# A fused transformer kernel: the next pair's rows are turned ahead of an expert pair's first layer, and the second bias is added by VectorE from a table

## The chip, the cores and the metric

The kernel runs on one core of a Trainium2 chip. Four compute engines work side by side, each with a queue of its own: TensorE (PE: matmuls and transposes into PSUM; PEld is its loading of weights), VectorE (DVE), ScalarE (ACT) and GpSimd (POOL). SyncE (SP) issues DMAs, and GpSimd issues the indirect ones. Engines wait for one another on semaphores. The metric is the device time of one execution in microseconds; lower is better.

## The reference

The input x is 4 x 512 tokens of 256 values. Six sublayers follow one another, each of a layer norm and a residual: a mixture of experts, rotary attention, the same mixture again, a gated FFN with a Hadamard transform, attention by random features, and the same FFN again. The change lies in the two mixtures alone:

```python
logits = x @ gate_w.T + gate_b
top_vals, top_idx = jax.lax.top_k(logits, 2)
routing = softmax(top_vals)
for e in range(8):
    h = x @ w1[e].T + b1[e]                       # 512 wide
    x_glu, x_lin = h[:, 0::2], h[:, 1::2]
    y = x_glu * sigmoid(1.702 * x_glu) * (x_lin + 1.0)
    ye = y @ w2[e].T + b2[e]                      # 256 wide
    out = out + ye * sum(routing * (top_idx == e))
```

## The kernel before, in words

`experts_stage` is called twice, as stage 0 and stage 1 (`which`). Each call has four parts: normalise, gate and choose (in stage 1 the norm was made before); sort the 4096 choices into blocks; run the blocks through the experts; add the results to x. Every matmul with real numbers is split: a value is kept as a high part (rounded) and a low part (the rest), and three products, high by high, low by high and high by low, stand for one.

**Blocks and pairs.** The choices are sorted by expert into NB = 40 blocks of 128 rows, each with one owner, the expert whose weights it uses; `owner_i` holds the owners as integers, and `owner_row` holds, on the rows of the bias tables, a one where a block's owner stands. Two blocks make a pair, so there are PAIRS = 20. The weights of all 8 experts lie in SBUF as `w[0]` (high) and `w[1]` (low).

**One pair j goes through these steps.** Gather: GpSimd fetches the 128 rows of each of its two blocks by an indirect DMA (L627) into one of AHEAD = 3 buffers. Turn: four transposes on TensorE (`turn`, L713) into one of two PSUM banks. ScalarE rounds the high part (`high_x`, L838), VectorE subtracts for the low part (`low_x`, L1047). First layer on TensorE (`first`): for each block one matmul 128x512 that spreads the first bias (L724, a one-hot row by a bias table) and six of 128x512 (L729); the weights' address comes from a register that is loaded with the block's owner (L707). ScalarE takes the sigmoid (L844), VectorE the gate and the product (L1055, L1062). TensorE turns the result (`turn_y`, L739), ScalarE and VectorE split it again (`high_y` L850, `low_y` L1067). Second layer on TensorE (`second`): for each block one matmul 128x256 for the second bias (L750, in the same way as the first) and six of 128x256 (L755). ScalarE copies the 128x512 result out of PSUM (`out`, L856) into `made`, and GpSimd scatters it by two indirect DMAs (L633) to `made_dram`.

**The order is written out by hand.** Each engine has its own loop over j in range(PAIRS + 2) with the pairs skewed. Ahead of TensorE's loop stand `turn(0)` and `turn(1)`; inside it the order is `first(j)`, `turn(j + 1)`, `turn_y(j - 1)`, `second(j - 2)`. ScalarE's is `high_x(j + 1)`, `sigmoid(j)`, `high_y(j - 1)`, `out(j - 2)`; VectorE's is `low_x(j + 1)`, `gate(j)`, `product(j)`, `low_y(j - 1)`. GpSimd's is `gather(j + 3)`, `scatter(j - 2)`. A step waits for what it reads and for the buffer that it writes: `second(j)` waits for `low_y(j)` and for `out(j - 1)`, `gather(j)` for `turn(j - 3)`, `scatter(j)` for `out(j)`, `out(j)` for `scatter(j - 2)`. `gated` and `y` have two buffers each. In the first four or five iterations ScalarE and VectorE also split a later stage's weights (`high_later` L860, `low_later` L1073), which SP loads one at a time into `later` (L577) once the owners are known.

**Ahead of the loop** the second bias is prepared: SP loads `b2` twice into rows of a cleared tile `b2_src`, ScalarE rounds it (L798), and VectorE makes `b2_row` (L938). In stage 1 the weights arrive shortly before the loop; TensorE makes filler matmuls (`spin`, L341) while it waits, and SP's last transfers ahead of `later` are the routes, stored and loaded back (L568, L570).

Of the kernel before, what the change touches and what calls it, by code (L numbers as in the profile page):

```python
# [6 lines left out]
ALU = mybir.AluOpType  # L7
# [395 lines left out]
def experts_stage(nc, g, ins, which, x_dram, f):  # L403


    with ExitStack() as ctx:  # L406
# [11 lines left out]
        top_atf = sb("top_atf", [P, TILES, 2])  # L418
        margin = sb("margin", [P, TILES])
# [9 lines left out]
        b2_row = sb("b2_row", [P, D], F32R)  # L429
# [3 lines left out]
        units = Region(nc, ctx, f"{tag}_units", 20480)  # L433
        b1_src = units("b1_src", [P, 2 * IC, P])
        b1_hi = units("b1_hi", [P, 2 * IC * P], F32R)
        b2_src = units("b2_src", [P, D])
        b2_hi = units("b2_hi", [P, D], F32R)
        units.again()
        sig = units("sig", [P, 2, IC, P])
        y = units("y", [P, 2, 2, IC, P])  # L440
# [24 lines left out]
        index_f = narrow("index_f", [P, 6, NB])  # L465
        narrow.again()
        xb = [narrow(f"xb{q}", [P, 2, 2, KC, P], F32R) for q in range(2)]
        gated = narrow("gated", [P, 2, 2, IC, P])
# [58 lines left out]
        def _(sp):  # L527
# [13 lines left out]
            def biases():  # L541
                sp.wait_ge(zeroed, 1)
                for r in (0, LO_ROW):
                    sp.dma_start(b2_src[r:r + E, :], ins["b2"]).then_inc(b2_here, 16)
                sp.dma_start(b1_all[:, :, :], ins["moe"].rearrange("e p n -> p e n")[:, :, REC_W1 + REC_W2:REC]) \
                    .then_inc(b1_here, 16)
# [12 lines left out]
            else:  # L559
# [5 lines left out]
                for e in range(E - LOADED, E):  # L565
# [5 lines left out]
                             .rearrange("r (p a) -> p r a", a=TILES)).then_inc(route_here, 16)  # L571
            sp.wait_ge(owner_done, 1)
# [31 lines left out]
        def _(pool):  # L604
            if which == 0:
                constants(nc, pool, g, pool_const)
            nc.gpsimd.memset(b1_src[:, :, :], 0.0)
            nc.gpsimd.memset(b2_src[:, :], 0.0).then_inc(zeroed, 1)
# [38 lines left out]
        def _(pe):  # L647
# [55 lines left out]
            pe.wait_ge(b_row, 2)  # L703
# [29 lines left out]
            def turn_y(j):  # L733
# [3 lines left out]
                for i in range(2):  # L737
                    for c in range(IC):
                        last = nc.tensor.transpose(Y_BANK[:, (i * IC + c) * P:(i * IC + c + 1) * P],  # L739
                                                   y[:, j % 2, i, c, :], g.ident[:, :])  # L740
                last.then_inc(y_turned, 1)

            def second(j):
# [4 lines left out]
                for i in range(2):  # L748
                    n = 2 * j + i
                    nc.tensor.matmul(O_BANK[:, i * D:(i + 1) * D], owner_row[:, n:n + 1].to_broadcast([P, P]),  # L750
                                     b2_row[:, :], start=(i == 0), stop=False, skip_group_check=True)
                    for c in range(IC):
                        weight = lambda q: w[q][:, bass.ds(mine[i], 1), REC_W1 + c * D:REC_W1 + (c + 1) * D]
                        for a, q in ((0, 0), (1, 0), (0, 1)):
                            last = nc.tensor.matmul(O_BANK[:, i * D:(i + 1) * D], yb[a][:, j % 2, i, c, :], weight(q),  # L755
                                                    start=False, stop=(c == IC - 1 and q == 1), skip_group_check=True)
# [3 lines left out]
            for j in range(PAIRS + 2):  # L760
                if j < PAIRS:
                    first(j)
                if 1 <= j < PAIRS - 1:
                    turn(j + 1)
# [20 lines left out]
        def _(act):  # L785
# [10 lines left out]
            def high_biases():  # L796
                act.wait_ge(b2_here, 32)
# [1999 lines left out]
```

## Time and profile before

| | before |
|---|---|
| runs, us | 1160.54, 1165.39, 1166.55 (median 1165.39) |
| profiled execution, us | 1163.04, span 1161.3 |
| mean granted TensorE clock | 0.924 |
| busy share of the span | PE 90%, PEld 73%, DVE 63%, ACT 39%, POOL 37% |
| instructions | 18292 |

The profiled execution is one run; its span goes from the first to the last instruction, and the whole is 1.7 us longer. Busy shares are means over stages with different limits, so what a change in one stage is worth must be read from that stage. A matmul's duration in a row includes its way through the array, while the next one starts before it ends: how long a matmul keeps the array is read from the distance between starts. In rows "[3.79 <-DVE moe_narrow_xb L1047]" says that the engine had idled for 3.79 us, and what ended it; "issue" is a wait for nothing that the profile shows, "remote" a semaphore whose release came from no event that the profile ties to it.

### The profile page before, as it was taken

The page shows a single profiled execution, that of the slowest core. Times are in us where ns is not written, and L with a number is a line of the kernel's source. Part 1 is how long each engine was busy: PE and PEld are TensorE (multiplying, and loading weights), DVE is VectorE, ACT ScalarE, POOL GpSimd, SP SyncE. Part 2 cuts the span into 40 slices and gives each one's busy share as a digit, 9 for nine tenths or more (in the row PEclk, how much of TensorE's full clock was granted, in tenths as well). Part 3 has the DMA queues.
Part 4 walks back from the last instruction along what each step waited for, and adds up shares of the span by engine and source line. Part 5 has one row for each costly group of instructions (what it writes and reads, how often), then busy time and mean ns, then how long its engine had stood idle before and what let it go on. Part 6 is the DMA issues. An engine that isn't in the chain of part 4 may idle for free. (4 is left out here: it accounts for less than half of the span.)

```text
span 1161.3 us, 18292 instructions
## 1 busy us (share of the span) xinstructions
PE 1040.3 (90%) x6327; PEld 853.1 (73%) x6327; DVE 732.3 (63%) x1755; ACT 448.4 (39%) x768; POOL 431.4 (37%) x473
## 2 busy tenths in 40 slices
PE   4898988579999998988989898999988998899997
PEld 3777877565666665567877787888877987788886
DVE  7934433598788886748444335766657987555653
ACT  4323323136575754524333231233335544232222
POOL 3045554236373731213455540000109998300000
PEclk8689999779899997996989898999998999999999
DMA  9024331500000010019452215000010030000000
GB/s 333 33 77 133 128 100 64 171 1 2 2 2 19 2 38 19 21 54 350 147 174 80 73 59 183 1 1 1 1 73 1 1 73 1 1 1 19 19 19 19
DMA packets 39339, 72.49 MB, mean 62 GB/s; under 512 B 10642, under 2 KB 28114, under 8 KB 38996
## 3 DMA queue, kind: packets, MB, share of 16 engines
q1 hardware_dynamic: 29460, 48.25, 12.4%
q0 software_dynamic: 7680, 20.98, 5.6%
q10 hardware_dynamic: 2112, 2.10, 0.5%
q8 instruction: 55, 0.90, 0.3%
q14 instruction: 32, 0.26, 0.1%
HBM read 47.04 MB, written 24.13 MB: 61 GB/s over the span
## 5 line engine op out<-in xcount | busy, mean ns | idle before, releaser
L2155 PE MATMUL ps<-xt,w 128*128 128x512 f32 x768 | 191.3, 399 | 4.1 <-PEq L406 2.7
L2155 PEld LDWEIGHTS ps<-xt,w 128*128 128x128 f32 x768 | 142.4, 191 | 33.7 <-DVE xt L161 4.6
L1835 DVE CUSTOM_DVE_ANT_0 ps<-ps,att_mask 128x128 f32<-128x128 f32 (+3 forms) x256 | 119.2, 517 | 27.8 <-PE ps L1384 27.8
L729 PE MATMUL ps<-moe_w,moe_narrow_xb 128*128 x480 | 133.5, 416 | 0.0
L633 POOL DMA_INDIRECT made_rows<-moe_units_made,moe_index x80 | 79.9, 999 | 105.8 <-ACT moe_units_made L856 89.2
L2249 DVE TENSOR_TENSOR had_gated<-ps,had_sig 128x512 f32<-128x512 f32 x64 | 44.3, 692 | 109.1 <-ACT had_sig L2208 109.1
L729 PEld LDWEIGHTS ps<-moe_w,moe_narrow_xb 128*128 128x128 f32 x480 | 96.5, 201 | 21.7
L1047 DVE TENSOR_TENSOR moe_narrow_xb<-ps,moe_narrow_xb 128x512 fp32r<-128x512 f32 x40 | 27.6, 691 | 134.3 <-ACT moe_narrow_xb L838 91.6
L127 POOL TENSOR_TENSOR var_eps<-bn,eps 128x4 f32<-128x4 f32 x24 | 7.8, 326 | 278.8 <-DVE bn L104 264.8
L1692 ACT ACTIVATE att_early_probs<-ps 128x384 f32<-128x384 f32 (+1 forms) x192 | 91.0, 528 | 51.9 <-PE ps L1399 51.3
L2208 ACT ACTIVATE had_sig<-ps 128x512 f32<-128x512 f32 x64 | 38.2, 597 | 185.5 <-PE ps L2155 185.5
L627 POOL DMA_INDIRECT moe_xs<-xn_rows,moe_index x80 | 78.4, 979 | 77.3 <-DVE moe_index L1028 44.1
L1275 POOL TENSOR_SCALAR_AFFINE_SELECT att_early_probs<-att_early_probs 128x256 f32<-128x256 f32 x128 | 54.5, 439 | 115.6 <-ACT att_early_probs L1692 115.4
L2169 PE MATMUL ps<-w,had_yhi 128*128 128x256 f32 x512 | 94.5, 283 | 1.8 <-DVE had_ylo L2261 1.8
L2169 PEld LDWEIGHTS ps<-w,had_yhi 128*128 128x128 f32 x512 | 82.9, 189 | 7.8 <-DVE had_ylo L2261 2.6
L838 ACT ACTIVATE moe_narrow_xb<-ps 128x512 fp32r<-128x512 f32 x40 | 23.8, 597 | 147.7 <-PE ps L713 99.1
L1384 PE MATMUL ps<-att_kt,att_qt 48*128 48x128 f32 (+3 forms) x256 | 65.1, 429 | 9.5 <-DVE att_q_stack L1835 7.3
L2169 PE MATMUL ps<-w,had_ylo 128*128 128x256 f32 x256 | 72.2, 282 | 0.0
L341 PE MATMUL ps<-column,ident 128*128 128x128 f32 x348 | 54.2, 329 | 17.6 <-DMA back<-made_rows 10.2
L2393 POOL TENSOR_TENSOR fea_inv_norm<-fea_norm,neg_half 128x24 f32<-128x24 f32 x16 | 66.8, 4174 | 6.5 <-DVE fea_norm L2649 6.5
L755 PE MATMUL ps<-moe_w,moe_units_yb 128*128 x480 | 67.8, 280 | 0.0
L341 PEld LDWEIGHTS ps<-column,ident 128*128 128x128 f32 x348 | 52.5, 243 | 18.9 <-DMA back<-made_rows 10.4
(286 smaller groups left out, 2248.9 us busy)
## 6 DMA issues: line engine op xcount, KB each, us to landing
moe_w<-in_moe SPq DMA_DIRECT2D x16, 768.0 KB, 8.2
back<-made_rows SPq DMA_DIRECT2D x16, 512.0 KB, 6.4
x<-x_turned SPq DMA_DIRECT2D x8, 512.0 KB, 6.7
low_weights<-moe_w SPq DMA_DIRECT2D x4, 768.0 KB
moe_w<-low_weights SPq DMA_DIRECT2D x4, 768.0 KB, 14.2
x<-in_x SPq DMA_DIRECT2D x4, 512.0 KB, 5.6
xn_rows<-moe_wide_xn SPq DMA_DIRECT2D x4, 512.0 KB, 10.5
moe_narrow_later<-in_w SPq DMA_DIRECT2D x4, 512.0 KB
```

The source lines that it names most:

```text
L341: nc.tensor.matmul(g.ps[:, bank, 0:P], g.ident[:, :], g.column[:, :], start=True, stop=True)
L627: nc.gpsimd.indirect_dma_start(out=xs[:, j % AHEAD, i, :], out_offset=None, in_=g.xn_dram[:, :], in_offset=at(0, 2 * j + i)).then_inc(gath ...
L633: nc.gpsimd.indirect_dma_start(out=g.made_dram[:, :], out_offset=at(1, 2 * j + i), in_=made[:, j % 2, i, :], in_offset=None) \
L729: last = nc.tensor.matmul(h_bank(j, i), xb[a][:, j % 2, i, k, :], weight(c), start=False, stop=(k == KC - 1 and c == 1))
L755: last = nc.tensor.matmul(O_BANK[:, i * D:(i + 1) * D], yb[a][:, j % 2, i, c, :], weight(q), start=False, stop=(c == IC - 1 and q == 1), s ...
L1275: last = nc.gpsimd.affine_select(block, block, [[0, 2], [1, P]], ALU.is_ge, 0.0, base=0, channel_multiplier=-1)
L1384: last = nc.tensor.matmul(g.ps[:, a, col:col + n], qt[at, w % 4, i * P:n], kt[at, w % 4, 0:n], start=True, stop=True)
L1692: nc.scalar.activation(probs[:, w % 3, a, at:at + n], g.ps[:, 2 + a, 0:n], ACT.Exp, scale=HD ** -0.5).then_inc(exp_done, 1)
L1835: last = nc.vector.tensor_tensor_reduce(g.ps[:, a, col:col + n], g.ps[:, a, col:col + n], mask[:, SEQ - n:SEQ], -1.0, 3.0e38, ALU.add, ALU ...
L2155: last = nc.tensor.matmul(g.ps[:, bank(n, half), :], w[a][:, k, c * P:(c + 1) * P], xt[low][:, b % 2, k, :], start=(k == 0 and q == 0), st ...
L2169: last = nc.tensor.matmul(o, a[:, n % 4, at], g.w2[w][:, c, :], start=(c == 0 and q == 0 and i % 2 == 0), stop=(c == HC - 1 and q == 2), s ...
L2393: nc.gpsimd.tensor_tensor(inv_norm[:, t % 4, :], norm2[:, t % 4, :], g.neg_half[:, 0:QKH], ALU.pow) \
```

## The change

On TensorE `turn(j + 1)` moves ahead of `first(j)`, and `second` loses its two bias matmuls, so its first weight matmul starts the sum. The second bias is loaded by SP as a table `b2_all` for all partitions (128 x 8 x 256, every partition the same 8 KB), after the routes are loaded back in stage 1 and after the last record in stage 0, ahead of SP's wait for the owners. `out` moves from ScalarE to the end of VectorE's iteration, ahead of `low_later`: two loads of owners into registers, the waits that ScalarE had, and two additions of 128x256, PSUM plus the table's row of the block's owner. Ahead of its loop VectorE waits for the owners and the table. `gated` and `y` become single buffers, with waits one pair closer, and some small tiles move to other regions of SBUF. The old preparation of the second bias goes.

```diff
             def biases():
-                sp.wait_ge(zeroed, 1)
-                for r in (0, LO_ROW):
-                    sp.dma_start(b2_src[r:r + E, :], ins["b2"]).then_inc(b2_here, 16)
...
+            sp.dma_start(b2_all[:, :, :], ins["b2"].partition_broadcast(P)).then_inc(b2_here, 16)
             sp.wait_ge(owner_done, 1)
...
-            nc.gpsimd.memset(b1_src[:, :, :], 0.0)
-            nc.gpsimd.memset(b2_src[:, :], 0.0).then_inc(zeroed, 1)
+            nc.gpsimd.memset(b1_src[:, :, :], 0.0).then_inc(zeroed, 1)
...
                 for i in range(2):
-                    n = 2 * j + i
-                    nc.tensor.matmul(O_BANK[:, i * D:(i + 1) * D], owner_row[:, n:n + 1].to_broadcast([P, P]),
-                                     b2_row[:, :], start=(i == 0), stop=False, skip_group_check=True)
                     for c in range(IC):
                         weight = lambda q: w[q][:, bass.ds(mine[i], 1), REC_W1 + c * D:REC_W1 + (c + 1) * D]
                         for a, q in ((0, 0), (1, 0), (0, 1)):
                             last = nc.tensor.matmul(O_BANK[:, i * D:(i + 1) * D], yb[a][:, j % 2, i, c, :], weight(q),
-                                                    start=False, stop=(c == IC - 1 and q == 1), skip_group_check=True)
+                                                    start=(i == 0 and c == 0 and a == 0 and q == 0),
+                                                    stop=(c == IC - 1 and q == 1), skip_group_check=True)
...
             for j in range(PAIRS + 2):
+                if 1 <= j < PAIRS - 1:
+                    turn(j + 1)
                 if j < PAIRS:
                     first(j)
-                if 1 <= j < PAIRS - 1:
-                    turn(j + 1)
...
             def high_biases():
-                act.wait_ge(b2_here, 32)
-                nc.scalar.activation(b2_hi[:, :], b2_src[:, :], ACT.Copy).then_inc(b_hi, 1)
...
-            def out(j):
-                act.wait_ge(o_ready, j + 1)
-                if j >= 2:
-                    act.wait_ge(scattered[j % 2], 32 * (j // 2))
-                nc.scalar.activation(made[:, j % 2, :, :], O_BANK, ACT.Copy).then_inc(out_done, 1)
...
-                if j >= 2:
-                    out(j - 2)
...
-                nc.vector.scalar_tensor_tensor(out=b2_row[:, :], in0=f32(b2_hi[:, :]), scalar=g.minus_low[:, :],
-                                               in1=b2_src[:, :], op0=ALU.mult, op1=ALU.add).then_inc(b_row, 1)
...
             def gate(j):
                 dve.wait_ge(sig_done, j + 1)
-                if j >= 2:
-                    dve.wait_ge(y_done, j - 1)
+                if j:
+                    dve.wait_ge(y_done, j)
...
             def product(j):
                 dve.wait_ge(gate_done, j + 1)
-                if j >= 2:
-                    dve.wait_ge(y_turned, j - 1)
+                if j:
+                    dve.wait_ge(y_turned, j)
...
+            def out(j):
+                mine = [nc.vector.value_load(owner_i[0:1, 2 * j + i:2 * j + i + 1], min_val=0, max_val=E - 1)
+                        for i in range(2)]
+                dve.wait_ge(o_ready, j + 1)
+                if j >= 2:
+                    dve.wait_ge(scattered[j % 2], 32 * (j // 2))
+                for i in range(2):
+                    last = nc.vector.tensor_tensor(made[:, j % 2, i, :], O_BANK[:, i * D:(i + 1) * D],
+                                                   b2_all[:, bass.ds(mine[i], 1), :], ALU.add)
+                last.then_inc(out_done, 1)
...
+            dve.wait_ge(owner_done, 1)
+            dve.wait_ge(b2_here, 16)
             low_x(0)
             for j in range(PAIRS + 2):
...
+                if j >= 2:
+                    out(j - 2)
                 if 0 <= j - 2 < len(jobs):
                     low_later(j - 2)
```

## Rows read from the trace of the kernel before

**Rows 1.** Windows, both expert loops: span, busy us by engine, PEclk, DMA, GB/s

```profile
66.00:202.00 136.00, 122.55 (x712) 105.68 (x712) 54.09 (x84) 44.26 (x83) 70.20 (x72) 0.96 0.30 99
...
554.00:691.00 137.00, 123.04 (x716) 106.41 (x717) 56.48 (x85) 46.31 (x83) 70.37 (x71) 0.95 0.32 107
```

**Rows 2.** Timeline, TensorE, a regular pair: start us, busy us, line, operation, count

```profile
127.41 0.60 PE L713 MATMUL ps<-ident,moe_xs 128*128 128x128 f32 x4
...
127.84 0.60 PE L739 MATMUL ps<-ident,moe_units_y 128*128 128x128 f32 x4
...
128.40 0.86 PE L755 MATMUL ps<-moe_w,moe_units_yb 128*128 x6
...
129.10 0.28 PE L750 MATMUL ps<-moe_b_row,moe_owner_row 128*128 128x256 f32 x1
...
129.22 0.88 PE L755 MATMUL ps<-moe_w,moe_units_yb 128*128 x6
...
129.94 0.40 PE L724 MATMUL ps<-moe_b_row,moe_owner_row 128*128 128x512 f32 x1
...
133.22 0.60 PE L713 MATMUL ps<-ident,moe_xs 128*128 128x128 f32 x4
```

**Rows 3.** Lines, loop of stage 0, last row stage 1: busy, mean, idle

```profile
L724 PE MATMUL ps<-moe_b_row,moe_owner_row 128*128 128x512 f32 x40 | 17.4, 434 | 11.3 <-DVE moe_narrow_xb L1047 7.3 <-issue 3.1 <-DVE moe_units_y L1062 0.9
...
L838 ACT ACTIVATE moe_narrow_xb<-ps 128x512 fp32r<-128x512 f32 x19 | 11.3, 597 | 56.9 <-PE ps L713 38.2 <-remote 18.7
...
L856 ACT ACTIVATE moe_units_made<-ps 128x512 f32<-128x512 f32 x20 | 12.0, 600 | 24.1 <-PE ps L755 14.1 <-remote 10.0
...
L633 POOL DMA_INDIRECT made_rows<-moe_units_made,moe_index x38 | 37.5, 988 | 51.1 <-ACT moe_units_made L856 43.6 <-issue 7.5
...
L1073 DVE TENSOR_TENSOR wout<-moe_narrow_later,wout 128x256 fp32r<-128x256 f32 x2 | 0.9, 426 | 3.9 <-ACT wout L860 3.9
...
L724 PE MATMUL ps<-moe_b_row,moe_owner_row 128*128 128x512 f32 x40 | 17.6, 439 | 12.5 <-DVE moe_narrow_xb L1047 11.3 <-issue 1.2
```

**Rows 4.** Timeline, three engines, around two holes of stage 0

```profile
110.22 0.60 PE L713 MATMUL ps<-ident,moe_xs 128*128 128x128 f32 x4
...
115.32 0.60 ACT L838 ACTIVATE moe_narrow_xb<-ps 128x512 fp32r<-128x512 f32 x1 [8.14 <-remote]
...
115.95 0.69 DVE L1047 TENSOR_TENSOR moe_narrow_xb<-ps,moe_narrow_xb 128x512 fp32r<-128x512 f32 x1 [8.77 <-ACT moe_narrow_xb L838]
...
116.70 0.50 PE L724 MATMUL ps<-moe_b_row,moe_owner_row 128*128 128x512 f32 x1 [3.79 <-DVE moe_narrow_xb L1047]
...
148.83 0.50 PE L724 MATMUL ps<-moe_b_row,moe_owner_row 128*128 128x512 f32 x1 [1.33 <-issue]
```

**Rows 5.** Timeline, three engines, start of stage 1's loop

```profile
552.25 0.47 SPq L577 DMA_DIRECT2D moe_narrow_later<-in_had  x1
...
553.34 1.29 DVE L1047 TENSOR_TENSOR moe_narrow_xb<-ps,moe_narrow_xb 128x512 fp32r<-128x512 f32 x2 [5.22 <-issue]
...
554.09 0.50 PE L724 MATMUL ps<-moe_b_row,moe_owner_row 128*128 128x512 f32 x1 [0.98 <-DVE moe_narrow_xb L1047]
```

**Rows 6.** Windows, stretches with a large hole

```profile
116.00:122.00 6.00, 5.30 (x18) 4.20 (x19) 2.53 (x4) 1.39 (x3) 3.42 (x4) 0.72 0.16 51
...
589.00:596.00 7.00, 6.47 (x17) 5.03 (x18) 3.65 (x5) 2.28 (x4) 3.94 (x4) 0.52 0.49 142
...
658.00:665.00 7.00, 6.48 (x20) 5.18 (x21) 2.35 (x4) 1.21 (x3) 3.93 (x4) 0.57 0.17 56
```

**Rows 7.** Instructions of line L707, stage 0: ns min/median/max

```profile
L707 PEldq TENSOR_LOAD <-moe_owner_i x79: 294/301/881, 65.8 to 198.8; - x79
...
L707 PEldq FUSED_REGOPS  x79: 151/151/156, 66.2 to 199.2; - x79
```

**Rows 8.** Timeline, GpSimd, an indirect issue of a regular pair

```profile
129.10 0.97 POOL L627 DMA_INDIRECT moe_xs<-xn_rows,moe_index  x1 [0.30 <-issue]
```

**Rows 9.** DMA issues, 60 to 210 us: KB each, us to landing

```profile
back<-made_rows SPq DMA_DIRECT2D x2, 512.0 KB, 4.5
```

More of the change, by code:

```diff
@@ L417, in experts_stage @@
         b1_all = sb("b1_all", [P, E, 2 * IC])
-        top_atf = sb("top_atf", [P, TILES, 2])
-        margin = sb("margin", [P, TILES])
         route = g.route if which == 0 else sb("route", [P, 2, TILES])
@@ L428, in experts_stage @@
         b1_row = sb("b1_row", [P, 2 * IC * P], F32R)
-        b2_row = sb("b2_row", [P, D], F32R)
+        b2_all = sb("b2_all", [P, E, D])
         AHEAD = 3
         xs = sb("xs", [P, AHEAD, 2, D])
-        units = Region(nc, ctx, f"{tag}_units", 20480)
+        units = Region(nc, ctx, f"{tag}_units", 15360)
         b1_src = units("b1_src", [P, 2 * IC, P])
         b1_hi = units("b1_hi", [P, 2 * IC * P], F32R)
-        b2_src = units("b2_src", [P, D])
-        b2_hi = units("b2_hi", [P, D], F32R)
         units.again()
-        sig = units("sig", [P, 2, IC, P])
-        y = units("y", [P, 2, 2, IC, P])
+        y = units("y", [P, 2, IC, P])
         yb = [units(f"yb{q}", [P, 2, 2, IC, P], F32R) for q in range(2)]
@@ L465, in experts_stage @@
         index_f = narrow("index_f", [P, 6, NB])
+        top_atf = narrow("top_atf", [P, TILES, 2])
+        margin = narrow("margin", [P, TILES])
         narrow.again()
         xb = [narrow(f"xb{q}", [P, 2, 2, KC, P], F32R) for q in range(2)]
-        gated = narrow("gated", [P, 2, 2, IC, P])
+        gated = narrow("gated", [P, 2, IC, P])
+        sig = narrow("sig", [P, 2, IC, P])
         later = narrow("later", [P, HID])
@@ L702, in _ @@
                     pe.wait_ge(low_here[e], 16)
-            pe.wait_ge(b_row, 2)
+            pe.wait_ge(b_row, 1)
             pe.wait_ge(owner_done, 1)
@@ L739, in turn_y @@
                         last = nc.tensor.transpose(Y_BANK[:, (i * IC + c) * P:(i * IC + c + 1) * P],
-                                                   y[:, j % 2, i, c, :], g.ident[:, :])
+                                                   y[:, i, c, :], g.ident[:, :])
                 last.then_inc(y_turned, 1)
@@ L934, in bias_rows @@
             def bias_rows():
-                dve.wait_ge(b_hi, 2)
+                dve.wait_ge(b_hi, 1)
                 nc.vector.scalar_tensor_tensor(out=b1_row[:, :], in0=f32(b1_hi[:, :]), scalar=g.minus_low[:, :],
                                                in1=Y_BANK, op0=ALU.mult, op1=ALU.add).then_inc(b_row, 1)
-                nc.vector.scalar_tensor_tensor(out=b2_row[:, :], in0=f32(b2_hi[:, :]), scalar=g.minus_low[:, :],
-                                               in1=b2_src[:, :], op0=ALU.mult, op1=ALU.add).then_inc(b_row, 1)
             if which == 0:
@@ L1052, in gate @@
                 dve.wait_ge(sig_done, j + 1)
-                if j >= 2:
-                    dve.wait_ge(y_done, j - 1)
-                nc.vector.tensor_tensor(gated[:, j % 2, :, :, :], h_part(j, 0), sig[:, :, :, :], ALU.mult) \
+                if j:
+                    dve.wait_ge(y_done, j)
+                nc.vector.tensor_tensor(gated[:, :, :, :], h_part(j, 0), sig[:, :, :, :], ALU.mult) \
                     .then_inc(gate_done, 1)
@@ L1059, in product @@
                 dve.wait_ge(gate_done, j + 1)
-                if j >= 2:
-                    dve.wait_ge(y_turned, j - 1)
-                nc.vector.scalar_tensor_tensor(out=y[:, j % 2, :, :, :], in0=h_part(j, 1), scalar=1.0,
-                                               in1=gated[:, j % 2, :, :, :], op0=ALU.add, op1=ALU.mult).then_inc(y_done, 1)
+                if j:
+                    dve.wait_ge(y_turned, j)
+                nc.vector.scalar_tensor_tensor(out=y[:, :, :, :], in0=h_part(j, 1), scalar=1.0,
+                                               in1=gated[:, :, :, :], op0=ALU.add, op1=ALU.mult).then_inc(y_done, 1)
             def low_y(j):
```

## The prediction

> **What bounds the kernel now.** I read the page's busy shares first: TensorE is busy for 90% of the span, no other engine for more than 63%. Then the two stretches that the diff touches, the expert loops of the two stages [rows 1]: TensorE is busy 122.55 of 136 us and 123.04 of 137 us at a granted clock of 0.96 and 0.95, VectorE 54 to 56, ScalarE 44 to 46, GpSimd 70. So TensorE's own queue sets the time, with some 14 us of holes in each loop. Then the timeline of one pair that runs without a hole [rows 2]: turn of the next pair's rows at 127.41, turn of the gated values at 127.84, second layer, first layer at 129.94, next turn at 133.22. The period is 133.22 − 127.41 = 5.81 us; the first layer takes 133.22 − 129.94 = 3.28, each turn 0.43, the rest is the second layer. Last, what ends TensorE's holes [rows 3]: nearly all stand ahead of the first matmul of the first layer (L724), 11.3 us in stage 0 and 12.5 us in stage 1, and 7.3 + 11.3 = 18.6 us of that ends with VectorE's low part of the turned rows (L1047).
>
> One such hole read closely [rows 4]: pair 8 is turned at 110.22 (four transposes, done by 110.66), ScalarE takes the high part only at 115.32, VectorE the low part at 115.95, and TensorE goes on at 116.70 after 3.79 us of idling. TensorE's signal reached ScalarE 4.66 us late; the row calls the releaser remote, and why it was held I can't tell. ScalarE's idle time ahead of L838 and L856 ends 18.7 and 10.0 us remote in stage 0 [rows 3], so such holds repeat, and they also delay the output (L856). In the order of before the turned rows have little cover: they are done at 127.84, need 0.60 + 0.69 us (L838, L1047), and are wanted at 129.94, which leaves 0.8.
>
> **The change part by part, against the profiled execution (span 1161.3, whole 1163.04 us).**
>
> Second bias off TensorE: two of the fourteen matmuls of each second layer go. One costs 129.22 − 129.10 = 0.12 us, and six of the others 129.10 − 128.40 = 0.70, or 0.117 each [rows 2]. 2 x 0.117 x 40 pairs = **9.4 us less**, on the bounding engine. The period becomes 5.81 − 0.23 = 5.57.
>
> Turn ahead of the first layer: the turned rows now have first layer 3.28, turn of y 0.43, second layer 1.40 and the next turn 0.43 between them and their use, 5.54 us for 1.29 us of work: 4.1 us of cover with the handovers in place of 0.8. A signal held 4.66 us as in [rows 4] would leave about 0.5 us of the hole. Of the 18.6 us I leave the 0.98 at the first pair of stage 1 [rows 5] (no earlier work there), and I add 2.4 us that is put down to issue: the 1.33 us at 148.83 [rows 4] and one like it of 1.06 in stage 1, where the low part had also just come. That is 20.0 us: seven large holes (3.79, 2.57, 1.33 in stage 0, 3.44, 1.06, 1.43, 4.47 in stage 1), **18.1 us**, and two small ones of the first iterations, **1.95 us**; I take all of it away and charge what is late next below. Bounds: 0 (the holds grow with the cover) and 20.
>
> Clock: after four of these holes the granted clock falls, from 1.00 full speed towards the 1.2 GHz level: 0.72 over 6 us twice (the second stretch is 164 to 170), 0.52 and 0.57 over 7 us [rows 6]. At those shares the lost work is at most 2 x 1.68 + 3.36 + 3.01 = 9.7; since the stretches hold some of the idling itself I take **8.7 us**, which goes with the holes. Bounds 0 and 9.7.
>
> What is late next: the output. Second layer j−1 waits for the output of j−2, which is allowed to come turn 0.43 + first 3.28 + turn 0.43 = 4.14 us after the second layer that made it. A hold as long as that of pair 8, 4.66, plus two additions of 128x256 at 0.43 (nearest row: L1073 with 128x256, 426 ns [rows 3]) makes 5.51: 1.4 us late. Of the seven holes the shortest comes from a hold too short for that; 6 x 1.4 = **8.4 us back**. Below it is 0 (no hold meets an output), above it each also loses about 1.6 of clock like the first fall in [rows 6], 8.4 + 7 x 1.6 = 19.6.
>
> Output on VectorE: per pair two register loads and two additions, while ScalarE loses its 600 ns (L856). The trace has no register load on VectorE; the nearest rows are TensorE's queue, 0.30 + 0.15 us [rows 7], so 0 (run ahead while the engine waits) to 0.9 us a pair. VectorE then has 4 x 0.69 + 2 x 0.43 + 0.9 = 4.5 us in a period of 5.57 and stays below TensorE: I take 0 outside the holds. If that cover is gone, 0.9 stands in each of the six late outputs, 5 us. The order of VectorE's queue: low x, gate, product, low y, output. Behind the output's waits (second layer done, scatter two pairs back done) stands the next low x, with 4.1 us of cover, and the next gate, which needs a first layer that ends 3.71 after that second layer anyway. The removed double buffers (gated, y) only order VectorE's own next product behind a turn of y one pair back, which TensorE does nearly a first layer earlier: 0.
>
> GpSimd: turns come earlier, so gathers are asked for earlier, but a pair must now be in place one first layer sooner. Four indirect issues a pair at 0.99 + 0.30 [rows 8] make 5.16 of 5.57 us. I take 0; that is a rival below.
>
> The bias table: 128 partitions x 8 KB = 1 MB, issued by SP after the routes' load. In stage 0 SP issues it behind the last record, which the weights' split has to follow before the loop can start, so the table is there: 0. In stage 1 the issue comes where the first job's load is now, at 552.25; VectorE's first low part, at 553.34 now [rows 5], has the new wait ahead of it, and behind it in its queue everything else of the loop. A load of 512 KB takes 4.5 us from issue to landing [rows 9]; 1 MB takes that or up to 1.6 times it: it lands at 552.3 + 0.4 + 4.5 = 557.2 at the earliest, 560 at the latest. The low part starts some 3.4 us later (to 6.1), TensorE idles from 553.1 to 557.5, and as after the holes above the first layer runs slow, 2.2 us more: **5.6 us**, bounds 3.4 and 9.
> The Trainium skill ("DMA: Bandwidth & Descriptors", section "Anatomy of one DMA — SWDGE (gpsimd) path") fits 2.0 us plus the bytes at 436 GB/s for a transfer, an estimate of 4.4 us for 1 MB. The trace has 4.5 us for half that size by SP's queue, so the row is the slower of the two; by the page the term would sit at its lower end.
>
> Small: VectorE's split of the second bias (L938), ScalarE's (L798), GpSimd's clear and SP's wait for it go from the stage starts, where TensorE waits for weights and routes: I take 0.
>
> Sum: −9.4 − 18.1 − 1.95 − 8.7 + 8.4 + 5.6 = −24.2. 1163.04 − 24.2 = 1138.8 us; the median of the runs stands 2.35 above the profiled execution, so **1141 us**. Its own range: without late outputs 1133, with late outputs at a slow clock 1152.
>
> **Rivals.**
> A, no change: the gathers take the holes' place. GpSimd issues for 5.16 us a pair and idles mostly until the output is there (43.6 us ahead of L633 [rows 3]); ScalarE waits 24.1 us in 20 outputs, 1.2 a pair, for it. If scatter, gathers and that wait stay in one chain, a pair takes 5.16 + 1.2 = 6.36, against now 5.81 + (18.1 + 1.95 + 8.7)/40 = 6.53: −6.8, and the table's 5.6 nearly eats it: 1164. For it: turns need their rows 3.28 us sooner. Against: in before there are three pairs of buffers, and no hole ends with a gather.
>
> B, slower: VectorE's order. If the output's wait sits at the head of VectorE's queue in every pair, that queue is the chain: 4.5 us of its own, 1.2 of waiting for the held signal, and the two ScalarE steps between its own, 2 x 0.6, so 6.9 us a pair against 6.53: +16, and with the table +21.6: 1187; if it holds in half of the pairs, 1179. It decides once VectorE's chain is over 6.53. For it: the holds are real, and the output now blocks five other operations. Against: gate and low x have 3.7 and 4.1 us before they are wanted.
> The Trainium skill ("TensorE: Matmul & The Clock Gate", section "Architectural detail: the array is 16× 32×32, not 1× 128×128") says that VectorE's queue is strictly first in, first out. The rows in which low x, gate, product and low y follow one another after 115.95 agree with it; by that rule nothing passes a waiting output, and B is how that would end.
>
> C, much faster: held signals are harmless with the new cover, and the table is there in time: −9.4 − 18.1 − 1.95 − 8.7 = −38.2, 1127.
>
> **How the numbers follow.** A difference under about 0.5%, 5.8 us, can't be told from no change here. Forecast 0.52, C 0.14, A 0.19, B 0.15. Faster by over 0.5% (under 1159.6): nearly all of the forecast, C, and a little of A: 0.70. Within: most of A and the forecast's worst bounds: 0.13. Slower: B and A with a table at its upper bound: 0.17. The range goes from C's 1127 less 2 to A's 1164 plus 3: 1125 to 1167, which leaves out B and a little of C.
>
> **What would show it.** Right: a period of about 5.57 us in a pair without holes; idle ahead of L724's successor ended by the low part of x nearly gone; a first pair of stage 1 some 4 us later, with VectorE's wait released by the table's load; holes ahead of the second layer ended by the output on VectorE. Wrong: TensorE idle ahead of the turn, ended by a gather (A); VectorE's output idle long in each pair with low x and gate late behind it (B); register loads on VectorE far over 0.9 us a pair; the table in place before the rows are (C).

## The result: slower by 1%

The changed kernel takes 1174.54 us (median of 10 runs, 1170.09 to 1181.70) where the kernel before takes 1164.12 (10 runs in the same comparison): a ratio of 1.0095, 95% interval 1.0067 to 1.0123. The forecast was 1141 us, its range 1125 to 1167. The profiled execution took 1171.94 us with a span of 1170.2, 8.9 us more than before.

**Where the 8.9 us lie.** From the first matmul of pair 0's first layer to that of pair 19, stage 0 took 66.49 to 189.46 before and 66.35 to 192.65 after, 3.3 us more; stage 1 took 554.09 to 678.42 and 559.90 to 686.02, 1.8 us more. Stage 1's start, from the turn of the first rows to the first layer, took 2.02 us before and 5.83 after, 3.8 us more. That is 8.9 already; what differs elsewhere cancels in the sum. The split is that of two single executions and rough: in the run with the small table, below, whose stage 0 has the changed kernel's own code, the same stretch took 122.6 us in place of 126.3.

The windows over both loops (as [rows 1]: span, busy us of PE, PEld, DVE, ACT, POOL, granted clock, DMA share, GB/s):

```profile
66.00:206.00 140.00, 120.82 (x672) 100.16 (x672) 68.18 (x124) 34.95 (x63) 71.51 (x72) 0.98 0.28 96
560.00:699.00 139.00, 119.94 (x679) 100.50 (x680) 70.69 (x124) 38.71 (x64) 67.74 (x68) 0.98 0.31 103
```

TensorE has less to do and a higher granted clock (0.98 against 0.96 and 0.95), and still the loops are longer. The lines of stage 0, which answer to [rows 3]:

```profile
L719 PE MATMUL ps<-moe_b_row,moe_owner_row 128*128 128x512 f32 x40 | 17.9, 448 | 4.2 <-issue 4.2
L747 PE MATMUL ps<-moe_w,moe_units_yb 128*128 x240 | 35.0, 296 | 8.6 <-DVE moe_units_made L1060 8.4 <-issue 0.2
L734 PE MATMUL ps<-ident,moe_units_y 128*128 128x128 f32 x80 | 12.2, 275 | 5.8 <-DVE moe_units_yb L1049 4.8 <-DVE moe_units_y L1044 0.8
L835 ACT ACTIVATE moe_narrow_sig<-ps 128x512 f32<-128x512 f32 x20 | 12.0, 598 | 57.2 <-remote 40.8 <-PE ps L724 13.3 <-issue 3.2
L841 ACT ACTIVATE moe_units_yb<-ps 128x512 fp32r<-128x512 f32 x20 | 11.9, 597 | 18.9 <-remote 13.1 <-PE ps L734 4.9 <-issue 0.8
```

The step forecast for the turn did happen: in stage 0 no hole ahead of the first layer (L719) ends with the low part of x any more. Other holes stand in its place, ahead of the second layer, ended by the output on VectorE (8.4 us), and ahead of the turn of y, ended by low y (4.8). The late signals have moved too: before they reached the high part of x and the output late (18.7 and 10.0 us remote, [rows 3]), now the sigmoid (40.8) and high y (13.1).

**One cycle of two pairs**, from the timelines of four engines of the changed kernel (in order of time):

```profile
117.10 0.60 PE L734 MATMUL ps<-ident,moe_units_y 128*128 128x128 f32 x4
...
120.10 0.60 ACT L835 ACTIVATE moe_narrow_sig<-ps 128x512 f32<-128x512 f32 x1 [5.96 <-remote]
...
122.96 0.60 ACT L841 ACTIVATE moe_units_yb<-ps 128x512 fp32r<-128x512 f32 x1 [2.26 <-remote]
...
123.03 0.69 DVE L1044 SCALAR_TENSOR_TENSOR moe_units_y<-ps,moe_narrow_gated 128x512 f32<-128x512 f32 x1 [1.61 <-remote]
123.64 0.68 DVE L1049 TENSOR_TENSOR moe_units_yb<-ps,moe_units_yb 128x512 fp32r<-128x512 f32 x1
125.04 0.76 DVE L1060 TENSOR_TENSOR moe_units_made<-ps,moe_b_all 128x256 f32<-128x256 f32 x2 [0.73 <-issue]
...
126.08 1.00 POOL L628 DMA_INDIRECT made_rows<-moe_units_made,moe_index  x1 [4.68 <-DVE moe_units_made L1060]
...
135.12 0.96 POOL L622 DMA_INDIRECT moe_xs<-xn_rows,moe_index  x1 [0.30 <-issue]
...
137.62 0.60 ACT L841 ACTIVATE moe_units_yb<-ps 128x512 fp32r<-128x512 f32 x1 [2.29 <-remote]
...
141.10 1.00 POOL L628 DMA_INDIRECT made_rows<-moe_units_made,moe_index  x1 [5.02 <-DVE moe_units_made L1060]
```

TensorE's turn of y, begun at 117.10, is done by 117.7, and ScalarE sees that signal at 122.96. VectorE then does, in the order of its queue, product (beside ScalarE's high y, which low y needs, so it delays nothing here), low y, two register loads (the 0.73 us of idling ahead of L1060) and the two additions; only then GpSimd may scatter, 126.08, 3.12 us after the release. It issues eight indirect DMAs without a pause, to 136.08. The next signals come 1.54 us behind the last, at 137.62. 3.12 + 10.00 + 1.54 = 14.66 us for two pairs, 7.3 a pair, where TensorE's own work is 5.57 by the forecast. Six such cycles follow one another in stage 0, between the scatters at 96.66 and 185.07.

That GpSimd's chain, not TensorE, sets the pace was to be read in the trace of before, in the very pairs that I took as free of holes. Its scatters there, and the last issue and the output between two of them:

```profile
125.21 1.00 POOL L633 DMA_INDIRECT made_rows<-moe_units_made,moe_index  x1 [2.70 <-ACT moe_units_made L856]
...
131.92 1.00 POOL L633 DMA_INDIRECT made_rows<-moe_units_made,moe_index  x1 [1.85 <-ACT moe_units_made L856]
...
135.80 0.96 POOL L627 DMA_INDIRECT moe_xs<-xn_rows,moe_index  x1 [0.30 <-issue]
...
137.71 0.60 ACT L856 ACTIVATE moe_units_made<-ps 128x512 f32<-128x512 f32 x1 [2.28 <-remote]
...
138.59 1.00 POOL L633 DMA_INDIRECT made_rows<-moe_units_made,moe_index  x1 [1.82 <-ACT moe_units_made L856]
```

They are 6.71 and 6.67 us apart while TensorE does a pair in 5.81 [rows 2]. The second distance is the chain: four issues to 136.76, the output's start 0.95 us behind the last of them, the next scatter 0.88 us behind that. TensorE runs ahead by 0.9 us a pair until its lead is used up, and then a large hole stands somewhere. On this reading the holes are in good part the balance of that, and not all stalls of their own; that reading is argued from these rows, and the turn alone, below, still gained 11 us by taking them away.

**The start of stage 1**, which answers to [rows 5], from the timelines of three engines:

```profile
553.63 0.47 SPq L567 DMA_DIRECT2D moe_b_all<-in_b  x1
...
559.15 1.29 DVE L1029 TENSOR_TENSOR moe_narrow_xb<-ps,moe_narrow_xb 128x512 fp32r<-128x512 f32 x2 [9.97 <-DMA moe_b_all<-in_b]
...
559.90 0.50 PE L719 MATMUL ps<-moe_b_row,moe_owner_row 128*128 128x512 f32 x1 [4.79 <-issue]
```

VectorE's first low part waits for the table's load, as forecast.

### The profile page after: what moved, and what is told of

Its sections match the earlier page's. It is cut to its first block and busy times, and to the rows that moved or that the text cites. A ratio compares the mean times of both kernels' runs of the same rounds, so it can differ in the third digit from the quotient of the medians.

```text
span 1170.2 us, 18490 instructions
## 1 busy us (share of the span) xinstructions
PE 1029.9 (88%) x6247; PEld 836.5 (71%) x6247; DVE 759.9 (65%) x1833; ACT 428.3 (37%) x726; POOL 431.8 (37%) x471
## 5 line engine op out<-in xcount | busy, mean ns | idle before, releaser
L724 PE MATMUL ps<-moe_w,moe_narrow_xb 128*128 x480 | 128.6, 404 | 0.7 <-issue 0.7
L628 POOL DMA_INDIRECT made_rows<-moe_units_made,moe_index x80 | 83.0, 1037 | 114.8 <-DVE moe_units_made L1060 96.8
L724 PEld LDWEIGHTS ps<-moe_w,moe_narrow_xb 128*128 128x128 f32 x480 | 92.4, 194 | 20.6 <-issue 0.4
L1037 DVE TENSOR_TENSOR moe_narrow_gated<-ps,moe_narrow_sig 128x512 f32<-128x512 f32 x40 | 27.5, 688 | 95.6 <-issue 59.6
L747 PEld LDWEIGHTS ps<-moe_w,moe_units_yb 128*128 128x128 f32 x480 | 60.5, 191 | 18.3 <-issue 18.3
```

Of the source, the lines that this page charges most:

```text
L628: nc.gpsimd.indirect_dma_start(out=g.made_dram[:, :], out_offset=at(1, 2 * j + i), in_=made[:, j % 2, i, :], in_offset=None) \
L724: last = nc.tensor.matmul(h_bank(j, i), xb[a][:, j % 2, i, k, :], weight(c), start=False, stop=(k == KC - 1 and c == 1))
```

## The experiments

The theory from here on: a pair takes as long as GpSimd's chain (four issues, then the late signal, then the way from the signal to the scatter), and the change makes the last of these longer. The rivals: turning ahead is what costs; VectorE's queue bounds the pair; TensorE bounds it. Ratios are to the kernel before in the same comparison, with their 95% intervals.

### Which part costs

**The turn alone.** The kernel before with TensorE's new order.

```diff
             for j in range(PAIRS + 2):
+                if 1 <= j < PAIRS - 1:
+                    turn(j + 1)
                 if j < PAIRS:
                     first(j)
-                if 1 <= j < PAIRS - 1:
-                    turn(j + 1)
```

> The kernel before with the turn ahead of the first layer and nothing else (second bias by matmul, output on ScalarE, two buffers of gated and y). Theory of the cycle: ScalarE puts the output out at once when the signals come, and the low part of x is no longer late, so most of the 18 us of holes and some of the slow clock go: 1140 to 1152 us. Rival (turning ahead itself makes GpSimd's bursts longer and costs): 1164 or more.

1151.82 us, 0.9906 (0.9866 to 0.9946): 11 us faster than before, so turning ahead does not cost. Of the kernels here that compute the whole reference it is the fastest, ahead of before and after. Its cycle, from the timelines of ScalarE and GpSimd:

```profile
114.17 0.60 ACT L844 ACTIVATE moe_units_sig<-ps 128x512 f32<-128x512 f32 x1 [5.19 <-remote]
...
115.14 0.61 ACT L856 ACTIVATE moe_units_made<-ps 128x512 f32<-128x512 f32 x1
...
116.02 1.00 POOL L633 DMA_INDIRECT made_rows<-moe_units_made,moe_index  x1 [3.38 <-ACT moe_units_made L856]
...
127.59 0.60 ACT L844 ACTIVATE moe_units_sig<-ps 128x512 f32<-128x512 f32 x1 [5.22 <-remote]
...
129.45 1.00 POOL L633 DMA_INDIRECT made_rows<-moe_units_made,moe_index  x1 [3.31 <-ACT moe_units_made L856]
```

The same picture, but from release to scatter it takes 1.85 us in place of 3.12; the cycle is 13.42 us against 14.66. The difference of 1.24 is that of the one step, 1.27.

**The moved bias alone.** The changed kernel with TensorE's old order (the same lines the other way round).

> The changed kernel with TensorE's old order, first layer ahead of the turn; the output stays on VectorE behind low y. Theory of the cycle: the holes of the low part come back on top of the late output, 1180 to 1195 us. Rival (turning ahead is what costs): about 1164 plus 5.8 for the late table less 9 for the bias matmuls, 1160 to 1166.

1186.25 us, 1.0227 (1.0166 to 1.0288): the moved bias costs 2.3% without the turn.

**Output back on ScalarE.** The changed kernel with the copy of before, so the second bias is left out:

```diff
# ScalarE, behind high_y(j - 1)
+                if j >= 2:
+                    out(j - 2)          # the copy of before, with its waits
# VectorE
-                if j >= 2:
-                    out(j - 2)
```

> The changed kernel with the output back on ScalarE as a copy, so the second bias is left out; the turn ahead, the 12 matmuls of the second layer, the single buffers and the table's load with its wait remain. Theory: it is the output behind product and low y on VectorE that makes the changed kernel slow; release to scatter falls from 3.1 to 1.9 us as in the run with the turn alone: loops as there (122 and 120.5 us from first to last first layer), plus 4 us for the table: 1150 to 1160. The bias matmuls' 9 us do not show, since TensorE does not bound these pairs. Rival (single buffers, or the shorter second layer, hurt): 1168 or more. Second rival (the bias matmuls' time shows in full): 1147 or less.

1155.32 us, 0.9975 (0.9950 to 1.0001). So 1.2% of the changed kernel's time is the output's move to VectorE, with its loads and additions: about 14 us, give or take 4.

**The same without the table.** Its load and VectorE's wait for it go as well.

> As the run with the output back on ScalarE (second bias left out, ratio 0.9975 to the kernel before), and without the bias table: no load of it, no wait of VectorE for it. Theory: the table's load behind the routes costs 3.8 us at the start of stage 1 and nothing else, so the ratio falls by 0.0033, to 0.994. Rival (the table's megabyte also disturbs the loop, or the single buffers are what separates that run from the one with the turn alone, 0.9906): 0.991 or less in the first case, 0.9975 in the second.

1149.43 us, 0.9924 (0.9895 to 0.9952). Against the run above the table is worth 0.5%, 6 us, give or take 4. Against the turn alone (0.9906) this kernel has 80 matmuls less and single buffers, and is no faster within the intervals: of the 9.4 us of the bias matmuls at most some 4 can be there, and no harm by the single buffers is seen.

### Is it the moment of the output?

**A later output and nothing else.** The turn alone, with two half copies ahead of the real one.

```diff
                     act.wait_ge(scattered[j % 2], 32 * (j // 2))
+                for i in range(2):
+                    act.wait_ge(spare_done, 2 * j + i)
+                    nc.scalar.activation(spare[:, :], O_BANK[:, 0:256], ACT.Copy).then_inc(spare_done, 1)
                 nc.scalar.activation(made[:, j % 2, :, :], O_BANK, ACT.Copy).then_inc(out_done, 1)
```

> The kernel before with the turn ahead, and ScalarE copies half of the output twice to a spare tile ahead of the real copy, so that each output comes some 0.85 us later with nothing else moved. Theory of the cycle: the time from the signals' release to the scatter enters the cycle of two pairs once or twice, in some 13 pairs of each stage: 11 to 22 us more than with the turn alone, a ratio of 1.000 to 1.009 where that had 0.9906. Rival (TensorE bounds the loop and has 3 us of room for the output): 0.990 to 0.993.

1160.17 us, 1.0018 (0.9998 to 1.0037), 0.0112 or 13 us above the turn alone. TensorE's and VectorE's work are the same, so the output's moment costs this through GpSimd. (ScalarE's own next steps come later too, but it idles for some 6 us ahead of the next release, so they are not what is waited for.) Two lines of ScalarE and two of GpSimd:

```profile
121.76 0.60 ACT L845 ACTIVATE moe_units_sig<-ps 128x512 f32<-128x512 f32 x1 [5.97 <-remote]
...
123.44 0.59 ACT L860 ACTIVATE moe_units_made<-ps 128x512 f32<-128x512 f32 x1
...
124.31 1.00 POOL L634 DMA_INDIRECT made_rows<-moe_units_made,moe_index  x1 [3.88 <-ACT moe_units_made L860]
...
138.29 1.00 POOL L634 DMA_INDIRECT made_rows<-moe_units_made,moe_index  x1 [3.84 <-ACT moe_units_made L860]
```

Release to scatter is 2.55 us here, scatter to scatter over two pairs 13.98 against 13.43.

**No register loads.** The changed kernel adds a fixed expert's row.

```diff
-                mine = [nc.vector.value_load(owner_i[0:1, 2 * j + i:2 * j + i + 1], min_val=0, max_val=E - 1)
-                        for i in range(2)]
...
-                                                   b2_all[:, bass.ds(mine[i], 1), :], ALU.add)
+                                                   b2_all[:, i, :], ALU.add)
```

> The changed kernel without VectorE's register loads: each addition takes a fixed expert's row of the table (so the second bias is another expert's in most blocks). Theory of the cycle: between the signals' release and the scatter stand product, low y, two loads and two additions, 3.1 us; without the loads it is 0.7 to 0.9 us shorter once in two pairs, in some 13 pairs of each stage: 8 to 12 us less, 1162 to 1167 where the changed kernel is at 1174.5. Rival (the loads run ahead while VectorE waits, and cost nothing): within 3 us of 1174.5.

1161.54 us, 1.0046 (1.0021 to 1.0070) against 1.0095: the loads are worth 0.5%, 6 us, give or take 4: more than nothing, and the middle lies below the 8 to 12 expected.

### Can the order within the engines mend it?

**Output ahead of the product, and ahead of the gate, on VectorE**, with the register loads ahead of the gate.

```diff
                 if j < PAIRS:
                     gate(j)
+                if j >= 2:
+                    out(j - 2, mine)    # in the second version ahead of gate(j)
+                if j < PAIRS:
                     product(j)
                 if 1 <= j <= PAIRS:
                     low_y(j - 1)
-                if j >= 2:
-                    out(j - 2)
```

> The changed kernel with VectorE's order alone changed: its two register loads stand ahead of the gate, and the output ahead of the product and of low y. Theory (a cycle: GpSimd issues eight indirect DMAs back to back, TensorE's signals are held until 1.5 us behind the last, then VectorE does product, low y and two register loads before the output lets the next scatter go): the output comes about 2 us sooner in each cycle of two pairs, some eight cycles a stage, so 20 to 30 us less, 1145 to 1155 us. Rival (turning ahead makes the gathers or GpSimd the bound, whatever VectorE's order): within 3 us of 1174. Second rival (VectorE's own time is the bound): within 3 us too, since the same instructions run.

> The changed kernel with VectorE's register loads and output ahead of the gate (the run before had them ahead of the product, 1173.5, with 2.3 us from the signals' release to the scatter). Theory of the cycle: release to scatter falls to 1.2 us, two pairs take 12.8 us in place of 13.85, 15 cycles: 1155 to 1163 us, still with 4 to 6 us for the table at stage 1's start. Rival (gate and product behind the output come too late for the turn of y): 1170 or more.

1173.47 us, 1.0105 (1.0062 to 1.0148), and 1175.41, 1.0160 (1.0126 to 1.0193): both expectations missed. An output put first makes its engine wait for a second layer, and what stands behind it comes late. The next run shows that more plainly.

**Output ahead of the sigmoid on ScalarE**, on top of the turn alone: `out(j - 2)` ahead of `sigmoid(j)` and `high_y(j - 1)`.

> The kernel before with the turn ahead of the first layer, as in the run that had that alone (1151.8), and with ScalarE's output ahead of the sigmoid and of high y. Theory of the cycle (eight issues 10.4 us, hold 1.4, then the way to the output): the output comes about 1 us sooner after each release, in 15 cycles over both stages: 1136 to 1146 us. Rival (the sigmoid now waits for a second layer, and gate and product come too late): 1152 or more.

1171.91 us, 1.0130 (1.0097 to 1.0163). The late signals are as good as gone (0.9 us remote on ScalarE in stage 0), and yet the loop is longer. TensorE's waits in stage 0, up to 192 us:

```profile
PE ps L750 <- issue: 5.1, 15, 0.5
PE ps L724 <- issue: 2.4, 7, 0.9
```

Fifteen small holes ahead of the second layer and seven ahead of the first. TensorE's queue loads the second layer's registers only behind a wait for low y (that of the turn of y), which now comes late; in one such pair two loads with their register work go from 130.7 to 132.1, and the second layer starts at 132.28, after 0.49 us of idling. With these holes TensorE takes 6.74 us for a pair (turn to turn, 120.43 to 127.17), so here its own order is as slow as GpSimd's chain.

**High y and output first, low y ahead of the gate**, which repairs that.

> The kernel before with the turn ahead, and another order on two engines: ScalarE high x, high y, output, sigmoid; VectorE low x, low y, gate, product. The run with the output ahead of the sigmoid and of high y showed no held signal at all, but low y came late and TensorE's queue, which loads its registers behind that wait, idled 0.4 to 0.5 us ahead of most second layers. Theory: with low y in time these gaps go and the output still comes at once: 6.0 to 6.3 us a pair, 1138 to 1150 us. Rival (GpSimd then issues almost without a pause and holds the signals again): a cycle as with the turn alone, 1152 or more.

1159.54 us, 1.0032 (1.0006 to 1.0059): between the two. It has the plainest form of GpSimd's chain, one pair at a time, with no long hold in it:

```profile
121.12 0.60 ACT L856 ACTIVATE moe_units_made<-ps 128x512 f32<-128x512 f32 x1 [2.10 <-PE ps L755]
...
121.99 1.00 POOL L633 DMA_INDIRECT made_rows<-moe_units_made,moe_index  x1 [1.72 <-ACT moe_units_made L856]
...
125.89 0.96 POOL L627 DMA_INDIRECT moe_xs<-xn_rows,moe_index  x1 [0.31 <-issue]
...
127.69 0.60 ACT L856 ACTIVATE moe_units_made<-ps 128x512 f32<-128x512 f32 x1 [1.96 <-PE ps L755]
...
128.57 1.00 POOL L633 DMA_INDIRECT made_rows<-moe_units_made,moe_index  x1 [1.72 <-ACT moe_units_made L856]
```

Output 0.87 us to the scatter, four issues to 126.85, output again 0.84 behind the last: 6.57 us a pair. Inside the loop that is a little less than the 6.71 of the turn alone (13.42 for two). It loses at the end: from the scatter of pair 14 on, when no gathers are issued any more, stage 0's last five pairs take 29.0 us, with the turn alone 24.2. None of the orders tried makes the chain clearly shorter.

### Is it GpSimd?

**Half of GpSimd's issues.** The changed kernel with the scatters as plain transfers by SP, and, in another run, with the gathers as plain transfers by ScalarE; both go to or from consecutive rows, so the choice of rows is left out.

```diff
-                    nc.gpsimd.indirect_dma_start(out=g.made_dram[:, :], out_offset=at(1, 2 * j + i),
-                                                 in_=made[:, j % 2, i, :], in_offset=None) \
+                    sp.dma_start(g.made_dram[n * P:(n + 1) * P, :], made[:, j % 2, i, :]) \
                         .then_inc(scattered[j % 2], 16)
```

> The changed kernel with the scatters as plain transfers of SP to consecutive rows (the rows do not go to their tokens), so GpSimd issues only the two gathers of a pair. Theory (GpSimd's back-to-back issues hold TensorE's signals and, with the wait for the output, make the cycle of two pairs): the holds of 3 to 5 us go, a pair takes 5.6 us, each loop about 112 us from first to last first layer against 126: 1140 to 1148 us. Rival (VectorE's queue with the output and its register loads bounds the pair): the pair stays near 6.6 us, 1165 or more.

> The changed kernel with the gathers as plain transfers of ScalarE's queue from consecutive rows (not the chosen rows), so GpSimd issues only the two scatters of a pair. Theory (any burst of GpSimd's issues holds TensorE's signals): as with plain scatters, 5.6 to 5.8 us a pair, 1140 to 1150 us. Rival (only scatters, that is writes to memory, hold the signals): holds of 3 us and more stay and the time stays above 1160.

1128.83 us, 0.9750 (0.9715 to 0.9786), and 1133.76, 0.9823 (0.9780 to 0.9866), with VectorE's work, its register loads and the late table all in place. The windows of the loops without scatters, and all but the last two groups of ScalarE's waits in stage 0:

```profile
66.00:176.00 110.00, 108.31 (x629) 93.60 (x630) 63.83 (x113) 33.09 (x60) 33.21 (x34) 0.98 0.37 117
540.00:652.00 112.00, 108.78 (x627) 94.18 (x627) 65.77 (x114) 34.69 (x60) 29.08 (x30) 0.96 0.38 121
```

```profile
ACT moe_narrow_sig L846 <- PE ps L735: 51.9, 18, 5.4
ACT moe_narrow_xb L840 <- PE ps L719: 16.8, 16, 1.2
ACT moe_narrow_sig L846 <- issue: 2.2, 1, 2.2
```

No wait ends remote, here or with plain gathers, in either stage, and TensorE is busy for 108 of 110 us: now it does set the time, 5.60 us a pair (the first layers of pairs 0 and 19 start at 66.25 and 172.67). This settles the rival that VectorE's queue bounds the pair. It also shows that two issues a pair, of either kind, hold no signal that is waited for.

**Scatters paced.** The turn alone, with a wait of GpSimd ahead of a pair's scatter.

```diff
                 pool.wait_ge(out_done, j + 1)
+                pool.wait_ge(h_ready, min(j + 4, PAIRS))
```

> The kernel before with the turn ahead, and GpSimd waits with a pair's scatter for the end of the first layer two pairs on, so its four issues start right behind that signal and no eight of them stand in a row. Theory (long rows of issues hold TensorE's signals): holds over 2 us become rare, 6.0 to 6.5 us a pair, a ratio of 0.975 to 0.990. Rival (the later scatter lengthens GpSimd's cycle by as much as the holds cost): 0.990 to 1.005.

1158.38 us, 1.0011 (0.9993 to 1.0029). No eight issues stand in a row any more, ScalarE's remote idling in stage 0 falls to 7.8 us (28.4 with the turn alone), and the time is worse. From the first first layer to the end of the last scatter, stage 0 takes 133.5 us against 134.7 with the turn alone, stage 1 139.3 against 133.3. In stage 1 two turns wait for gathers, which the paced GpSimd issued later:

```profile
575.48 0.99 PE L714 MATMUL ps<-ident,moe_xs 128*128 128x128 f32 x4 [2.60 <-DMA moe_xs<-xn_rows,moe_index]
...
592.12 0.66 PE L714 MATMUL ps<-ident,moe_xs 128*128 128x128 f32 x4 [2.88 <-DMA moe_xs<-xn_rows,moe_index]
```

Long holds go with long rows of issues; taking them away this way gains next to nothing where it does no harm.

### The table

**Loaded earlier:** in stage 1 right behind the first two weight records.

> The changed kernel with one move: in stage 1 SP issues the bias table's load right behind the first two weight records, not behind the routes. Theory: the late table holds VectorE's first low part to 559.15 us where the kernel before had it at 553.34, so 5.8 us of the changed kernel's loss sits there; expected 1169 us against 1174.5, first matmul of the first layer of stage 1 near 554 to 555. Rival (the weights are late in both and set this start, or the 1 MB pushes them back by as much): no gain, 1174.

1174.95 us, 1.0086 (1.0039 to 1.0133): no gain. The weights, which TensorE waits for there, come later (first turn at 558.83, after 2.62 us of idling for the stored low weights, where the changed kernel has it at 554.07); from turn to first layer it is 2.5 us.

**Small:** one expert's row, 128 KB, in stage 1, added to every block there.

> The changed kernel with one expert's row (128 KB on all partitions in place of 1 MB) loaded in stage 1 and added to every block there. Theory: the first low part of stage 1 no longer waits for the table, turn to first layer takes 2.4 us again in place of 6.2: 4 us less, about 1170. Rival (the time is lost to something else at that place): turn to first layer stays near 6 us, 1174.

1165.12 us, 1.0072 (1.0040 to 1.0104).

```profile
552.66 1.29 DVE L1032 TENSOR_TENSOR moe_narrow_xb<-ps,moe_narrow_xb 128x512 fp32r<-128x512 f32 x2 [7.85 <-DMA moe_b_all<-in_b]
```

Issued at 549.27, this eighth of the table still arrives only in time for 552.66, 3.4 us, against 553.63 to 559.15, 5.5 us, for the whole. From turn to first layer it is 4.3 us, where 2.4 was expected and the changed kernel takes 5.8: most of the delay is that a load is waited for there at all.

## Why the prediction was wrong, step by step

**What bounds the kernel: the step that failed.** "TensorE's own queue sets the time" was read from its busy share and from a pair of 5.81 us. In the same pairs GpSimd's chain took 6.7. Every gain worked out on TensorE had to pass through that chain, which I had put at 0 (four issues, 5.16 us, "I take 0; that is a rival below").

**Second bias off TensorE, −9.4:** not to be seen (0.9924 without those matmuls against 0.9906 with them; the intervals leave room for some 4 us). The period of 5.57 us was reached, 5.60, only with half of GpSimd's issues.

**Turn ahead, −18.1 − 1.95, and the clock, −8.7:** the turn alone gave 11 us (0.9906). The holes of the low part went, and the granted clock over the loops rose (0.99 and 1.00 with the turn alone, 0.96 and 0.95 before), but the larger part of the time came back in waits for the sigmoid, high y and the output, since GpSimd's chain was no shorter.

**What is late next, +8.4, with 0 to 5 for the loads:** the place was right, the size wrong. It was priced as six single delays. In fact the output's extra 1.3 us enters nearly every cycle of two pairs: 14 us (1.0095 against 0.9975), of which about 6 are the register loads. One load takes about what TensorE's row said [rows 7]:

```profile
L1054 DVEq TENSOR_LOAD <-moe_owner_i x40: 298/304/551, 80.7 to 203.2; - x40
```

With 0.19 us of register work each they are 0.73 us in the cycle shown; they do not run ahead of the release, because they stand in VectorE's queue behind low y, and start only with it (123.6). The Trainium skill ("TensorE: Matmul & The Clock Gate", section "Architectural detail: the array is 16× 32×32, not 1× 128×128") calls VectorE's queue strictly first in, first out, and the trace agrees: product, low y, loads and additions follow in order from 123.03.

**Table, +5.6:** right in mechanism and within its bounds. TensorE starts 3.8 us later after its turn (forecast 3.4, though a landing at 557.2 against 553.34 would have made it 3.9), and the granted clock is 0.72 over the 6 us behind it, where before it was 1.00 (554 to 560): 1.7 us of lost work, forecast 2.2. The two runs with and without the table give 6 ± 4. The load took 5.5 us from issue to the low part. The Trainium skill ("DMA: Bandwidth & Descriptors", section "Anatomy of one DMA — SWDGE (gpsimd) path") fits 2.0 us plus the bytes at 436 GB/s to transfers that GpSimd issues, an estimate of 4.4 us for 1 MB; this load, issued by SP, took longer.

**The rivals.** A named the chain that decides, "scatter, gathers and that wait", but priced it at 6.36 us a pair with the output's wait as it was on ScalarE; the plainest cycle measured is 6.57, and the changed kernel's 7.3. B had the sign and the cause, the output behind VectorE's other work with held signals, but made VectorE the bound; runs with half of GpSimd's issues show that it is not. The two together are what happened: B's delay inside A's chain. Neither was put at more than 0.19.

**Open:** why TensorE's signals arrive late while GpSimd issues indirect DMAs. Halving the issues ends it, either half, and with the output ahead of the sigmoid it is nearly gone too; the runs do not show what holds the signals.

## What to carry to other kernels

A stretch of the bounding engine without holes does not prove that it sets the pace: compare its period with that of every other engine in the same stretch, the one that issues the DMAs included, and see whose is longer. Where an engine with a small busy share waits once a cycle for a result, moving that result to another engine's queue costs what stands ahead of it there, once in every cycle. A gain worked out on an engine that only catches up with such a chain is worth no more than the chain lets through: here 11 us of the 28.75 put on the turn and the clock.

## What the runs showed of the hardware

While GpSimd issues indirect DMAs without a pause, some of TensorE's semaphore signals reach ScalarE and VectorE late, in the cycle shown by over 5 us (turn of y done by 117.7, seen at 122.96), and the last one held comes 0.8 to 1.5 us behind the last issue. Not every signal is held: in the same trace a turn begun at 128.17 and 1.06 us long is seen at 129.26, between two issues. With two issues a pair in place of four no remote wait is left in ScalarE's rows. TensorE's register loads stood in its queue behind an unfinished semaphore wait: behind a late low y two loads took 1.4 us, of which 0.3 us a time showed as idling ahead of the second layer (5.1 us in fifteen holes).
